# A Fourier operator's layer phases with sweep edges reordered, spectral weights halved in traffic and stores moved to the loading queue

## The diff under test

- `load_weights` loads each spectral weight once, into 32 rows, in 16 parts, one in each of the first 16 groups of the sweep (before: four transfers of 1152 KB in the first four groups, each weight twice). GpSimd writes the other 32 rows out of place from the loaded ones, with two operations on each piece in place of three, and begins at group 1 in place of group 3.
- The stores of the field are issued by SyncE behind the loads, each half as soon as it is evicted.
- The product of `gacc` with the channel weights moves from ahead of the mixing to behind it.
- The first inverse turn moves into the normalization chain's wait for TensorE, and TensorE begins the first pixels before the chain's end.
- After the last group, TensorE does the forward transform ahead of the moments, and the last modes are copied by ScalarE and VectorE, not by GpSimd.

```diff
 
-def turn_weights(eng, done, K, piece, earlier=None):
-
-    w, tmp, base = K["mixw"], K["mixtmp"], 3 * (piece if earlier is None else earlier)
+def turn_weights(eng, done, K, piece):
+
+    w = K["mixw"]
     k, t = piece // PIECES, piece % PIECES
-    rows = slice(64 * k + C, 64 * k + 2 * C)
     size = C * MODES // PIECES
-    re, im = (w[rows, size * t:size * t + size, j] for j in range(2))
-    at_least(eng, done, base)
-    eng.tensor_copy(tmp[rows, :], re).then_inc(done, 1)
-    eng.wait_ge(done, base + 1)
-    eng.tensor_scalar(re, im, -1.0, None, ALU.mult).then_inc(done, 1)
-    eng.wait_ge(done, base + 2)
-    eng.tensor_copy(im, tmp[rows, :]).then_inc(done, 1)
-    eng.wait_ge(done, base + 3)
-
-
-def load_weights(eng, done, K, fw, layer, block):
-
-    k = block // 2
-    src = fw[k][layer].rearrange("i o x y r -> i (o x y) r")
-    eng.dma_start(K["mixw"][C * block:C * block + C], src).then_inc(done, 16)
+    cols = slice(size * t, size * t + size)
+    rows, turned = slice(64 * k, 64 * k + C), slice(64 * k + C, 64 * k + 2 * C)
+    eng.tensor_scalar(w[turned, cols, 0], w[rows, cols, 1], -1.0, None, ALU.mult).then_inc(done, 1)
+    eng.tensor_copy(w[turned, cols, 1], w[rows, cols, 0]).then_inc(done, 1)
+
+
+def load_weights(eng, done, K, fw, layer, part):
+
+    k, size = part // (PIECES // 2), 2 * C * MODES // PIECES
+    cols = slice(size * (part % (PIECES // 2)), size * (part % (PIECES // 2)) + size)
+    src = fw[k][layer].rearrange("i o x y r -> i (o x y) r")[:, cols]
+    eng.dma_start(K["mixw"][64 * k:64 * k + C, cols], src).then_inc(done, 16)
...
     ve.memset(acc[:, :], 0.0).then_inc(s.s_ready, 1)
-    if not first:
-        dve.wait_ge(s.gw_done, 1)
-        ve.tensor_tensor(K["gw"][:, :], zb[0:C, 1, 1, 0:P], K["wall"][0:C, :], ALU.mult).then_inc(s.gw_ready, 1)
...
-    if not first:
-        pe.wait_ge(s.wall_in, 64)
-        nc.tensor.matmul(zb[0:C, 1, 1, 0:P], K["gacc"][:, :], K["wall"][:, :], start=True, stop=True).then_inc(s.gw_done, 1)
     zw = K["pwbd"][:, :] if first else K["wbd"][:, 1, :]
     for n in range(NB):
         k6, xq, nb = n // 3, n % 3, n % 2
         at_least(pe, s.zt_done, 2 * (n - 1))
-        if n == 1 and not first:
-            pe.wait_ge(s.gw_ready, 1)
...
         ins.then_inc(s.mix_done, 1)
-
-
-def norm_vector(nc, dve, s, K, B, first, scale_bias, w, t, st, ones, ps):
+    if not first:
+        pe.wait_ge(s.wall_in, 64)
+        pe.wait_ge(s.ev_v, NB - 1)
+        nc.tensor.matmul(yb[0:C, 0, 1, 0:P], K["gacc"][:, :], K["wall"][:, :], start=True, stop=True).then_inc(s.gw_done, 1)
+
+
+def gram_weights(nc, dve, s, K, product):
+
+    dve.wait_ge(s.gw_done, 1)
+    nc.vector.tensor_tensor(K["gw"][:, :], product, K["wall"][0:C, :], ALU.mult).then_inc(s.gw_ready, 1)
+
+
+def norm_vector(nc, dve, s, K, B, first, scale_bias, w, t, st, ones, ps, between=None):
...
     dve.sem_inc(s.aggr, 1)
+    if between is not None:
+        between()
     dve.wait_ge(s.pe_step, 1)
...
@@ -860,18 +865,22 @@
             channel_weights(eng, s, K, par, layer + 1, 1, s.next_in)
             eng.wait_ge(s.mix_done, NB)
             for i in range(n):
-                if i < 4:
-                    load_weights(eng, s.mixw_in, K, fw, layer + 1, i)
+                if i < PIECES:
+                    at_least(eng, s.w_fix, 4 * (i - 3))
+                    load_weights(eng, w_in[i % 4], K, fw, layer + 1, i)
                 if i + 1 < n:
                     load(i + 1, 0)
                     load(i + 1, 1)
+                for half in range(2):
+                    eng.wait_ge(s.uo_ready, 4 * i + 2 * half + 2)
+                    store_half(eng, i, half)
             eng.wait_ge(s.next_in, 64)
             for b in range(4):
                 eng.wait_ge(u_out[b], 64 * len(range(b // 2, n, 2)))
 
...
         def _(pool):
-            for i in range(n):
+            for i in range(n - 1):
                 pool.wait_ge(s.sp_ready, i + 2)
...
                 pool.wait_ge(s.sx_done, 4 * i + 4)
-                if i == 3:
-                    pool.wait_ge(s.mixw_in, 64)
-                if 3 <= i < 3 + PIECES:
-                    for piece in range(2 * (i - 3), 2 * (i - 3) + 2):
+                if 1 <= i < 1 + PIECES:
+                    pool.wait_ge(w_in[(i - 1) % 4], 16 * ((i - 1) // 4 + 1))
+                    for piece in range(2 * (i - 1), 2 * (i - 1) + 2):
                         turn_weights(pool, s.w_fix, K, piece)
+                    pool.wait_ge(s.w_fix, 4 * i)
 
...
         def _(act):
@@ -904,9 +913,9 @@
             for i in range(n):
                 evict(i, 0, 0)
                 evict(i, 1, 1)
-                act.wait_ge(s.uo_ready, 4 * i + 4)
-                store_half(act, i, 0)
-                store_half(act, i, 1)
+            act.wait_ge(s.sp_ready, n + 1)
+            for k in range(2):
+                nc.scalar.copy(*last_modes(1, k)).then_inc(s.lx_ready, 1)
...
             spectrum_turn(0)
+            if not first:
+                gram_weights(nc, dve, s, K, M["yb"][0:C, 0, 1, 0:P])
             dve.wait_ge(s.zt_done, 2 * NB)
             dve.wait_ge(s.ms_done, 2 * NB)
             dve.wait_ge(s.par_in, 16 * 12)
-            norm_vector(nc, dve, s, K, G * n, first, scale_bias, n_w, n_t, n_s, n_1, ps[:, 0, 0])
+            norm_vector(nc, dve, s, K, G * n, first, scale_bias, n_w, n_t, n_s, n_1, ps[:, 0, 0], lambda: inverse_turn(0))
             ve.memset(K["gacc"][:, :], 0.0).then_inc(s.gm_ready, 1)
             dve.sem_inc(s.sp_ready, 1)
-            inverse_turn(0)
             spectrum_turn(1)
...
                 if i >= 1:
                     rows_turn(i - 1)
-                    gram_sum(i - 1)
+                    if i < n:
+                        gram_sum(i - 1)
                 if i < n:
                     pixels_turn(i, 0, 0)
                 if i >= 1:
                     modes_turn(i - 1)
+                if i == n:
+                    dve.wait_ge(s.sp_ready, n + 1)
+                    for k in range(2):
+                        ve.tensor_copy(*last_modes(0, k)).then_inc(s.lx_ready_v, 1)
+                    gram_sum(n - 1)
                 if i + 1 < n:
                     inverse_turn(i + 1)
                 if i < n:
...
             mix_tensor(nc, pe, s, K, M, first)
@@ -1043,16 +1059,18 @@
             norm_tensor(nc, pe, s, K, first, n_t, n_s, n_1, ps[:, 0, 0])
             if not first:
                 pe.wait_ge(s.w_in, 64)
-            pe.wait_ge(s.t_ready, 1)
+            pe.wait_ge(s.aggr, 2)
             pixels(0, 0)
             pixels(0, 1)
             spectrum(1)
             with pe.Fori(1, n) as i:
                 pixels(i, 0)
                 pixels(i, 1)
-                forward(i - 1, True)
+                forward(i - 1)
                 spectrum(i + 1)
-            forward(n - 1, False)
+            y_product(n - 1, False)
+            x_product(n - 1)
+            moments(n - 1, False)
...
             mix_vector(nc, dve, s, K, M, False)
+            gram_weights(nc, dve, s, K, M["yb"][0:C, 0, 1, 0:P])
```

More of the change, by code:

```diff
@@ L818, in layer_phase @@
         n_1 = ctx.enter_context(nc.sbuf_tensor(f"n_1{tag}", [P, P if first else 1], F32))
+        w_in = [s.mixw_in, s.w_tmp, s.mix_low, s.mix_high]
         u_in, u_out = [s.u_in0, s.u_in1], [s.u_out0, s.u_out1, s.u_out2, s.u_in2]
@@ L829, in store_half, with last_modes @@
                 eng.dma_start(field, v[rows, 1 + b].rearrange("p (g m) -> p g m", g=G)[:, :, cols]).then_inc(u_out[2 * b + half], 16)
+        def last_modes(j, k):
+            return (view[64 * k:64 * k + 64, :, j, :, G * (n - 1):G * n],
+                    sp[64 * j:64 * j + 64, :, :, 16 * k:16 * k + M1].rearrange("p g k x -> p k x g"))
         block = ctx.enter_context(nc.Block())
@@ L1032, in x_product, with forward @@
                 transform_x(nc, K, ps[:, 0], at).then_inc(s.fx_done, 1)
-            def forward(i, more):
-                y_product(i, more)
-                moments(i, more)
+            def forward(i):
+                y_product(i, True)
+                moments(i, True)
                 x_product(i)
@@ L1274, in operator @@
     K = {
-        "mixw": sb("mixw", [P, C * MODES, 2]), "mixtmp": sb("mixtmp", [P, C * MODES // PIECES]), "xm": sb("xm", [P, (2 * HALF + 8) * B]), "images": B,
+        "mixw": sb("mixw", [P, C * MODES, 2]), "xm": sb("xm", [P, (2 * HALF + 8) * B]), "images": B,
         "wbd": sb("wbd", [P, 2, P]), "pwbd": sb("pwbd", [P, P]), "pst": sb("pst", [P, 4]), "gram": sb("gram", [P, 4]),
```

## What the kernel has to compute

```python
for i in range(4):                                   # v: 128 images, 32 channels, 64 x 64
    x_ft = rfft2(v)
    out1 = einsum('bixy,ioxy->boxy', x_ft[:, :, :12, :12], W1[i])     # complex weights
    out2 = einsum('bixy,ioxy->boxy', x_ft[:, :, -12:, :12], W2[i])
    x1 = irfft2(both placed in zeros)
    x2 = einsum('bcxy,cd->bdxy', v, w_w[i]) + w_b[i]
    v = x1 + x2
    v = (v - mean(v)) * rsqrt(var(v) + eps) * bn_g[i] + bn_b[i]       # over images and pixels
    if i < 3: v = relu(v)
out = einsum('bcxy,cu->bxyu', v, q_w) + q_b
...                                                   # then attention and experts on the rows
```

## Where the time went without the edit

| | us |
|---|---|
| median of 3 runs (lowest, highest) | 2991.04 (2977.08, 2993.22) |
| profiled execution: its time, its span | 2986.11, 2984.2 |
| TensorE matmuls busy | 2410.9 (81%) |
| VectorE, ScalarE, GpSimd busy | 1990.0, 966.1, 632.0 |
| granted TensorE clock, mean | 0.891 of full |
| first product with the channel weights (L996) of two following groups late in layer 1 | starts at 1080.12 and 1093.54, 13.42 apart |
| the field's next load issued between the two | from 1082.85 |

### Its profile

The page is one execution under the profiler, slowest core; times in us unless marked ns, Lnnn a source line. Parts: engine busy times, 40 slices in busy tenths (PEclk is TensorE's granted clock), DMA queues, the critical chain, the costliest instruction groups (busy, mean ns, idle before and its releaser), DMA issues. The chain is left out here.

```text
span 2984.2 us, 190623 instructions
## 1 busy us (share of the span) xinstructions
PE 2410.9 (81%) x88014; PEld 1501.0 (50%) x88014; DVE 1990.0 (67%) x3148; ACT 966.1 (32%) x1518; POOL 632.0 (21%) x759
## 2 busy tenths in 40 slices
PE   5699999778999997699999748416587772799999
PEld 3366666445666663466666412102476661444444
DVE  6478888665888876488888520073567756477676
ACT  3333333242333324233333310011011110577776
POOL 1025431101544210045522000000345430000000
PEclk9699999888999998799999879759677766999999
DMA  3456666428999981799999459920222200788886
GB/s 80 98 149 169 155 164 160 131 83 258 307 314 318 309 253 50 242 307 311 315 312 306 148 182 428 278 67 7 73 75 62 68 22 14 126 135 142 141 142 109
DMA packets 250768, 522.80 MB, mean 175 GB/s; under 512 B 76687, under 2 KB 124111, under 8 KB 229391
## 3 DMA queue, kind: packets, MB, share of 16 engines
q1 hardware_dynamic: 133480, 310.93, 37.9%
q10 hardware_dynamic: 117111, 209.49, 24.4%
HBM read 305.55 MB, written 214.78 MB: 174 GB/s over the span
## 5 line engine op out<-in xcount | busy, mean ns | idle before, releaser
L897 ACT ACTIVATE p_v<-p_ps,k_scale_bias 128x1024 f32<-128x1024 f32 x384 | 441.5, 1201 | 925.0 <-PE p_ps L777 882.7
L878 POOL COPY k_xm<-p_sp 64x288 f32<-64x288 f32 x384 | 267.9, 698 | 1168.3 <-DVE p_sp L310 1151.6
L300 DVE STREAM_TRANSPOSE p_vt<-p_v 128x1024 f32<-128x1024 f32 x384 | 451.1, 1213 | 9.7 <-ACT p_v L897 9.1
L777 PEld LDWEIGHTS p_ps<-k_idfty,p_t 32*64 32x64 f32 x24576 | 293.3, 135 | 189.6 <-issue 189.6
L2110 DVE TENSOR_TENSOR x_ht<-x_ht,x_mask 128x384 f32<-128x384 f32 x512 | 261.9, 554 | 148.2 <-ACT x_ht L2081 109.8
L2081 ACT ACTIVATE x_ht<-x_ph,w_b 128x384 f32<-128x384 f32 x576 | 303.2, 578 | 141.1 <-PE x_ph L2133 141.0
L305 DVE STREAM_TRANSPOSE p_at<-p_ps 128x1024 f32<-128x1024 f32 x192 | 228.5, 1228 | 169.4 <-PE p_ps L278 169.4
L777 PE MATMUL p_ps<-k_idfty,p_t 32*64 32x64 f32 x24576 | 321.2, 237 | 20.7 <-issue 20.5
L786 PEld LDWEIGHTS p_ps<-p_vt 128*32 128x32 f32 x24576 | 221.7, 110 | 115.7 <-issue 115.7
L2149 PE MATMUL x_pe<-x_ht,w_w 64*64 64x384 f32 x2304 | 245.8, 488 | 17.0 <-DVE x_ht L2110 10.2
L786 PE MATMUL p_ps<-p_vt 128*32 128x32 f32 x24576 | 233.4, 199 | 29.1 <-issue 29.0
(11 more groups left out here) (310 smaller groups left out, 2842.3 us busy)
## 6 DMA issues: line engine op xcount, KB each, us to landing
field<-p_v ACTq DMA_DIRECT2D x768, 256.0 KB, 4.4
p_v<-field SPq DMA_DIRECT2D x128, 1024.0 KB
x_mask<-expert_weights SPq DMA_DIRECT2D x32, 1536.0 KB, 14.8
l_v<-field SPq DMA_DIRECT2D x16, 2048.0 KB, 27.2
k_xm<-field SPq DMA_DIRECT2D x12, 2048.0 KB, 27.5
k_mixw<-in_L_tok_fw_dram SPq DMA_DIRECT2D x12, 1152.0 KB, 9.3
at_cf<-state_coefficients SPq DMA_DIRECT2D x32, 384.0 KB
k_mixw<-field SPq DMA_DIRECT2D x4, 2048.0 KB, 25.0
```

The costliest lines, as they stand in the source:

```text
L300: return nc.vector.transpose(cols(vt), cols(px.rearrange("p (g m) -> p g m", g=G)))
L777: ins = nc.tensor.matmul(ps[64 * a1:64 * a1 + 64, g, col:col + S], lines, K["idfty"][rows, :], start=False, stop=True, skip_group_check=True)
L878: nc.gpsimd.tensor_copy(view[64 * k:64 * k + 64, :, j, :, G * i:G * i + G], sp[64 * j:64 * j + 64, :, :, 16 * k:16 * k + M1].rearrange("p ...
L897: nc.scalar.activation(field[:, 2 * q:2 * q + 2, CH * half:CH * half + CH], ps[:, e, 2 * q:2 * q + 2, :], ACT.Relu, bias=bias, scale=scale ...
```

## Timing with the edit

Change in run time: -1.7%.

| | before | after |
|---|---|---|
| median of 4 runs each (us) | 2989.56 | 2939.32 |
| lowest to highest | 2977.08 to 2993.22 | 2931.59 to 2940.97 |
| ratio, 95% interval | | 0.9834, 0.98 to 0.9868 |
| span of the profiled execution | 2984.2 | 2929.8 |

The kernel became 1.7% faster, 50 us. The profiled spans lie 54.4 us apart.

What follows compares the result with a forecast made beforehand. The prediction took TensorE to set the pace inside the sweeps, with gains only at the edges (24 us) and sweep starts (24 us): 2991 - 48 = 2943 us, range 2900 to 2985.

Steps and rivals of the forecast that it cites:

- TensorE sets the pace inside a sweep: Inside the sweeps, groups follow every 13.42 us with hardly a gap; no matmul leaves a group, so those stretches stay unchanged.
- Sweep start: Start of each sweep, where TensorE stopped on issue up to 7.41 us: some 8 us back in each of three, 24 us.
- The reason: At sweep starts, weight transfers of 1152 KB in the queues were taken to slow TensorE's instruction supply.
- The row I read as a sign of it: Start of layer 2's sweep: two field loads took 7.54 us to issue while weight transfers stood in the queues.
- Wall weights: Start of the mixing: TensorE idles until these land, 5.1 us from issue; no longer waiting gives 3.5 us per edge.
- Sweep end: After the last group: moments put behind the transform and two engines copying the last modes take about 3 us off.
- Inverse turn in the chain's wait: Between mixing and first pixels: moving the first inverse turn (2.38 us) into the normalization chain's wait gives about 1.5 us.
- The way it could have gone wrong: One queue carries loads and stores less well: each of 62 groups grows 1 us, about 3005 us; slower given 0.07.
- the edges: Ends and starts of phases: sweep end, wall weights and inverse turn together, 8 us at each of three edges, 24 us.

## Review

### Why the prediction was right

I had predicted 2943 us, and the kernel took 2939.32, with ratio 0.9834 (0.98 to 0.9868) to before. The main cause is how the next layer's spectral weights are loaded. Before, each sweep of 32 groups began with four transfers of 1152 KB, one in each of its first four groups, whose packets of 36,864 bytes held a DMA engine for 2.82 us each; instructions for TensorE then came late, and ScalarE's issues of the stores took longer. With only the new loading and turning of the weights put into before, the kernel took 2945.18 us beside 2983.7, ratio 0.9873. The three reorderings alone gave 0.9939, and the move of the stores to the other queue 1.0005.

- **TensorE sets the pace inside a sweep, and nothing changes there.** Right: 28 groups of each of three layers took 1127.0 us before and 1127.2 after, 13.42 us a group. One exception I did not see: group 3 of each sweep took 16.7 to 19.0 us in before, since ScalarE was still issuing the stores of group 2 (10.2 to 11.3 us for eight of them) when it should have evicted group 3. With the new weight loading it takes 13.4.
- **Sweep start, 24 us over three sweeps.** Right in place, and near in size partly by luck: 28.4 us in the profiles, from first pixels to the third group's moments, but only 13.0 of them are idle time on issue (49.1 us before, 36.1 after), which is all that I had reasoned from. Another 6.9 us are the wait for ScalarE that I had not seen, and 8.1 us are the same matmuls done faster, at granted clocks of 0.78, 0.81 and 0.86 in the three layers where they were 0.71, 0.75 and 0.77.
- **The reason: instruction supply slowed by the weights' transfers.** Right for the stops: each one on issue of over 1 us there, before and after, ended 1.2 to 1.6 us after a packet of instructions had ended, and the longest waits for such a packet to begin fell from 5.1 to 1.6 us. No wait there was for a load of the field. Where I went by the bytes, it was mainly the length of the packets. The old transfers with rows cut in eight, same bytes in the same groups, brought 18.4 of the 26.5 us that the new loading alone brings there (ratio 0.9898). The other 8 us stay unexplained. Instructions are not all that long packets delay: two transfers in long packets, put into groups 4 and 5 of after, where the code has run, cost 16 us in layers 1 and 2, with TensorE waiting up to 5.08 us for a late load of the field.
- **The row I read as a sign of it.** I took 7.54 us for the issue of two field loads as a load queue held up by weights. With 144 KB of weights ahead in place of 1152 KB, the same two took 7.49 us. The second load waits for TensorE's second half, so the row said nothing on the queue.
- **Wall weights, 3.5 us at each of three edges.** About right in the sum, not edge by edge. With only this product moved behind the mixing the kernel took 2979.89 us beside 2985.95 (ratio 0.9966), and the three edges became 7.7, 0.5 and 1.9 us shorter. At the start of layer 2, TensorE's idle time fell only from 11.18 to 9.61 us, since the engines were not ready before then.
- **Sweep end, 3 us each.** Somewhat too large: the reordering alone shortened it by 5.9 us over three layers (ratio 0.9975, with an interval that reaches 1.0007). Both edge terms together, with the wall weights, made 14.5 us and not 19.5.
- **Inverse turn in the chain's wait, 1.5 us each.** Too small: 3.0 us each on average, 8.9 in all. TensorE's first products had been held by the turn as well, and then began before the chain had ended.
- **The way it could have gone wrong.** One queue does carry loads and stores as well as two. With the stores alone moved the 28 groups took 1129 us and the ratio was 1.0005; with the stores put back in after, the ratio was 0.9835, as with them moved.

The sum, 24 for the sweep starts and 24 for the edges, stands beside 28.4 and 23.4 us in the profiles. Its errors of single terms partly cancelled, and one of the two sums rests on parts that I had not priced.

### What to carry to other kernels

Look at how long one packet of a bulk transfer holds a DMA engine, not only at its bytes: a prefetch that has a whole sweep to arrive should go in short rows and small parts. When it goes mattered little then: 16 short parts in groups 4 to 19 in place of 0 to 15 gave 0.9812 beside 0.9834. An engine that issues transfers and also computes can be late with its own work, since one issue took 6.06 us here while long packets ran. A wait that you take off an engine is worth only the distance to the next one behind it, so read when the other engines are ready before you price it. Work that fits into another engine's latency is worth its own time and also that of those whom it kept waiting.

### What the runs showed of the hardware

- One packet of 36,864 bytes took 2.82 us, one of 4,608 bytes 0.18 to 0.22 us, one of 8,192 bytes 0.31 us. Per byte the long ones are the slowest: 13 GB/s on one engine, against 21 to 27.
- Loads and stores of 2 MB each in 13.42 us went by one queue at 312 to 313 GB/s, and by two at 312, with the DMA engines busy 0.94 to 0.97 of the time, and the 28 groups of the three layers took 1127.0 us with two queues, 1127.2 and 1129.2 with one.
- TensorE's stops on issue at a first passage through a loop end with packets of instructions of 16,384 bytes, which took 0.9 to 1.8 us: 181 stops of over 1 us in the sweep starts of fourteen kernels each ended 1.1 to 1.8 us after one.
- While packets of 36,864 bytes ran from 1252.40 to 1258.74, one issue of a store by ScalarE lasted from 1252.66 to 1258.72; the next ones took 0.46 to 0.98 us.
- The first passage through the sweep's code still costs TensorE 13.9 us of stops on issue in layer 2 of after, with 144 KB of weights in each group, and 36.1 us over the three layers. Leaving the weights out altogether brought these to 30.0 us and took only 2.0 us off the three starts. The rest belongs to the fetching itself or the field's own traffic beside it; which of them wasn't tried.
